# Setup laid anew and the last two normalisations by channel chunk in a four-layer convolution kernel

### What does this kernel compute?

```python
def _gn(v, G=32, eps=1e-05):
    B_, C_, H_, W_ = v.shape
    g = v.reshape(B_, G, C_ // G, H_, W_)
    m = jnp.mean(g, axis=(2, 3, 4), keepdims=True)
    s = jnp.var(g, axis=(2, 3, 4), keepdims=True)
    return ((g - m) / jnp.sqrt(s + eps)).reshape(v.shape)

def _L0_conv_ref(feature, conv_w, conv_b):        # 5x5 correlation of unit vectors, then a 1x1 layer
    norm = jnp.sqrt(jnp.sum(feature * feature, axis=1, keepdims=True))
    fn = feature / jnp.maximum(norm, EPS)
    fp = jnp.pad(fn, ((0, 0), (0, 0), (PAD, PAD), (PAD, PAD)))
    corr = jnp.stack([jnp.sum(fp[:, :, r:h + r, cc:w + cc] * fn, axis=1) for cc in range(K) for r in range(K)], axis=1)
    cat = jnp.concatenate([feature, corr], axis=1)
    return jax.nn.relu(jnp.einsum('oc,bchw->bohw', conv_w, cat) + conv_b[None, :, None, None])

def _L1_conv_ref(x, ...):                         # in-projection, conv of 3 taps, permuted selective scan
    xz = jax.nn.silu(jnp.einsum('oc,bchw->bohw', in_proj_w, x) + in_proj_b[None, :, None, None])
    x_ssm, res, gate = jnp.split(xz, 3, axis=1)
    xf = silu(depthwise_conv3(x_ssm) + dw_b)
    perm = argsort of a Mobius map of the grid, one per head
    dt, B_t, C_t = split of (dbc_w @ xf + dbc_b), gathered by perm
    y = selective_scan(xf gathered by perm, dt, A, B_t, C_t, D), gathered back
    y = y * jax.nn.silu(gate) + res
    return jax.nn.silu(jnp.einsum('oc,bchw->bohw', out_proj_w, y) + out_proj_b[None, :, None, None])

x = x + _L0_conv_ref(_gn(x), ...)                 # x is (8, 512, 32, 32), float32
x = x + _L1_conv_ref(_gn(x), ...)
x = x + (einsum('oi,nihw->nohw', w2, _gn(x)) + bias2)
x = x + (einsum('oi,nihw->nohw', w3, _gn(x)) + bias3)
```

### What was edited?

At the start the image is loaded ahead of all weights. L2's and L3's weights are loaded once L0's low parts are made, and in other buffers than before. The scores are computed in steps between the first splits and written per head. Scales are found in three exchanges (L0; the in-projection; L2 and L3) where there were two. The first normalisation no longer waits for the last weight loads. `rank_step` counts one of 16 steps of the ranks: two steps stand within L0, one among the second splits, five ahead of the conv's chunks, one ahead of dbc and seven where head 1's count stood. The ACT passes of L2's and L3's weights and their low parts move into the scan of image 0, and there ACT's fillers wait for the ranks, as the scores now lie in `res` and the room for comparing in `gate`. The passes of the in-projection's weights are spread over L0's units.

At the end, image 7 has its third and fourth normalisation by channel chunk: moments, group mean on PE, power and bias of one chunk at a time, each as soon as that chunk of the layer before is added, and L3's input lies in `buf_a`. The other images keep theirs. The arithmetic of the result is the same.

```diff
-        stage = {"L0": spare[:, 0:KC * C], "L2": flat(res)[:, KC * C:2 * KC * C], "L3": buf_b[:, 0:KC * C]}
-        in_stage = [flat(gate)[:, 0:3 * C], flat(gate)[:, 3 * C:6 * C], flat(res)[:, 0:3 * C], spare[:, 5 * C:8 * C]]
+        stage = {"L0": spare[:, 0:KC * C], "L2": spare[:, 0:KC * C], "L3": spare[:, KC * C:2 * KC * C]}
+        in_stage = [flat(gate)[:, 0:3 * C], flat(gate)[:, 3 * C:6 * C], buf_b[:, 0:3 * C], buf_b[:, 3 * C:6 * C]]
...
-        score_rows = (buf_b[:, KC * C:KC * C + HEADS * N], spare[:, 0:HEADS * N])
-        cmp_room = (rows[:, ROW_SPARE:ROW_SPARE + N // 2 + 2 * P], spare[:, HEADS * N:HEADS * N + N // 2 + 2 * P])
+        score_rows = [res[:, h, :] for h in range(HEADS)]
+        cmp_room = flat(gate)[:, 6 * C:6 * C + N // 2 + 2 * P]
...
+            for k in range(KC):
+                eng.dma_start(X[0][:, k, :], d["x"][0, k * P:(k + 1) * P, :]).then_inc(s["x_in"], 16)
             weights("L0")
-            eng.wait_ge(s["pad_zero"], 1)
-            eng.dma_start(bass.AP(d_norm.tensor, d_norm.offset, [[N + REACH, 2], [1, REACH]]), zero_pad).then_inc(s["pad_out"], 16)
-            eng.wait_ge(s["pad_out"], 16)
             eng.wait_ge(s["w_corrz"], 1)
             for r in range(3):
                 eng.dma_start(corr_stage[32 * r:32 * r + TAPS, :], d["wct"]).then_inc(s["w_in_L0"], 16)
-            for k in range(KC):
-                eng.dma_start(X[0][:, k, :], d["x"][0, k * P:(k + 1) * P, :]).then_inc(s["x_in"], 16)
             weights("in")
+            eng.wait_ge(s["pad_zero"], 1)
+            eng.dma_start(bass.AP(d_norm.tensor, d_norm.offset, [[N + REACH, 2], [1, REACH]]), zero_pad).then_inc(s["pad_out"], 16)
+            eng.dma_start(w_dbc[:, :, :], d["wdbct"].rearrange("(k p) o -> p k o", p=P)).then_inc(s["rest_in"], 16)
+            eng.dma_start(w_out[:, :, :], d["woutt"].rearrange("(k p) o -> p k o", p=P)).then_inc(s["rest_in"], 16)
+            eng.wait_ge(s["p_score"], SCORES)
+            for h in range(HEADS):
+                eng.dma_start(d_score[h], score_col[:, NT * h:NT * h + NT]).then_inc(s["score_out"], 16)
+            eng.wait_ge(s["score_out"], 16 * HEADS)
+            for h in range(HEADS):
+                eng.dma_start(score_rows[h], d_score[h].rearrange("p q -> (p q)").unsqueeze(0).broadcast_to([P, N])).then_inc(s[f"score_in{h}"], 16)
+            eng.wait_ge(s["w_lo_L0"], KC + 1)
             weights("L2")
             weights("L3")
-            eng.dma_start(w_dbc[:, :, :], d["wdbct"].rearrange("(k p) o -> p k o", p=P)).then_inc(s["par_in"], 16)
-            eng.dma_start(w_out[:, :, :], d["woutt"].rearrange("(k p) o -> p k o", p=P)).then_inc(s["par_in"], 16)
+            eng.wait_ge(s["pad_out"], 16)
...
+            in_low(0)
+            in_low(1)
+            l0_add(0, 0, 0)
+            in_low(2)
+            l0_add(0, 0, 2)
+            in_low(3)
+            l0_add(0, 0, 4)
+            l0_add(0, 0, 6)
...
+                if first:
+                    filler(3)
+                    rest_weights()
+                    filler(2)
+                    eng.wait_ge(s["p_rank"], HEADS)
+                    filler(4)
+                else:
+                    filler(9)
...
+                    for u in range(7):
                         out_evac(m, u)
-                for k in range(KC):
-                    normalize(m, 2, k, X[z])
-                if last:
+                    normalize(m, 2, 0, X[z], True)
+                    out_evac(m, 7)
+                    for k in range(1, KC):
+                        normalize(m, 2, k, X[z], True)
                     for k in range(KC):
-                        normalize(m, 3, k, X[z])
-                else:
+                        normalize(m, 3, k, X[z], True)
...
+            def chunk_moments(m, g, k, raw):
+                aggregate(m, g, k, raw)
+                mean, second, sq = (st[g][:, k:k + 1, j] for j in range(3))
+                wait(eng, f"gn_raw{g}", m, raw + 1)
+                TT(mean, mean, shift[:, g - 2, k:k + 1], ALU.subtract).then_inc(s[f"gn_stat{g}"], 1)
+                wait(eng, f"gn_stat{g}", m, 3 * k + 1)
+                TT(sq, mean, mean, ALU.mult).then_inc(s[f"gn_stat{g}"], 1)
+                wait(eng, f"gn_stat{g}", m, 3 * k + 2)
+                TT(second, second, sq, ALU.add).then_inc(s[f"gn_stat{g}"], 1)
+            def chunk_bias(m, g, k):
+                mean, second, sq, var, rs, off = (st[g][:, k:k + 1, j] for j in range(6))
+                wait(eng, f"gn_sum{g}", m, k + 1)
+                eng.tensor_copy(st[g][:, k, 0:2], gn_ps[g][:, k, :]).then_inc(s[f"gn_var{g}"], 1)
+                wait(eng, f"gn_var{g}", m, 4 * k + 1)
+                TT(sq, mean, mean, ALU.mult).then_inc(s[f"gn_var{g}"], 1)
+                wait(eng, f"gn_var{g}", m, 4 * k + 2)
+                STT(var, second, EPS, sq, ALU.add, ALU.subtract).then_inc(s[f"gn_var{g}"], 1)
+                TT(mean, mean, shift[:, g - 2, k:k + 1], ALU.add).then_inc(s[f"gn_var{g}"], 1)
+                wait(eng, f"gn_var{g}", m, 4 * k + 4)
+                wait(eng, f"gn_rstd{g}", m, k + 1)
+                STT(off, mean, -1.0, rs, ALU.mult, ALU.mult).then_inc(s[f"gn_bias{g}"], 1)
...
             input_stats(0, 0)
+            score_factors()
             variance(0, 0)
-            for n, (k, v) in enumerate(wchunks["L0"]):
-                eng.wait_ge(s["w_hi_L0"], n + 1)
-                low("L0", k, v).then_inc(s["w_lo_L0"], 1)
-            eng.wait_ge(s["w_hi_L0"], KC + 3)
-            STT(w_corr[64:96, :], corr_stage[64:96, :], par[64:96, SCL:SCL + 1], w_corr[64:96, :],
-                ALU.mult, ALU.subtract).then_inc(s["w_lo_L0"], 1)
+            maxima("L0", L0_VIEWS[0:2], 0)
             bias(0, 0)
+            maxima("L0", L0_VIEWS[2:5], 2)
+            eng.wait_ge(s["w_max"], 5)
+            eng.tensor_reduce(par[:, 44:45], wmax[:, 0:5], AX.X, ALU.max).then_inc(s["w_maxc"], 1)
+            scales(0, 1, 0)
             for k in range(KC):
                 split(0, 0, k)
-            def late_scales():
-                maxima("in", [v for _, v in wchunks["in"]], 5)
-                maxima("L2", [v for _, v in wchunks["L2"]], 9)
-                maxima("L3", [v for _, v in wchunks["L3"]], 13)
+                for n in range(4 * k, min(4 * k + 4, 14)):
+                    score_step(n)
...
+            def last_layers(m, z):
+                for u in range(8):
+                    if u == 7:
+                        split(m, 2, 0)
+                    out_unit(m, z, u)
+                    out_stats(m, z, u)
+                    if u >= KC:
+                        chunk_moments(m, 2, u - KC, u + 1 + u - KC)
+                    if u > KC:
+                        chunk_bias(m, 2, u - KC - 1)
+                split(m, 2, 1)
+                chunk_bias(m, 2, 3)
+                split(m, 2, 2)
+                split(m, 2, 3)
+                for u in range(8):
+                    add_unit(m, z, u, 2)
+                    l2_stats(m, z, u)
+                    if u % 2:
+                        chunk_moments(m, 3, u // 2, u + 1 + u // 2)
+                    if 4 <= u < 7:
+                        chunk_bias(m, 3, u - 4)
+                    if 5 <= u < 7:
+                        split(m, 3, u - 5, True)
+                chunk_bias(m, 3, 3)
+                split(m, 3, 2, True)
+                split(m, 3, 3, True)
+                for u in range(8):
+                    add_unit(m, z, u, 3)
...
+                if t == 1:
+                    low_l0()
+                    maxima("in", IN_VIEWS[0:1], 5)
+                if t == 3:
+                    maxima("in", IN_VIEWS[1:2], 6)
+                if t == 5:
                     largest(0, 0)
+                    maxima("in", IN_VIEWS[2:3], 7)
             diagonal_of(0, NT - 1)
             largest(0, 1)
+            maxima("in", IN_VIEWS[3:4], 8)
             norms_out(0)
-            late_scales()
-            count_ranks(0)
-            late_lows()
+            in_scales()
+            small_factors()
             corr_factors(0)
             corr_low(0, 0)
             corr_low(0, 1)
-            eng.wait_ge(s["w_lo_in"], KC)
-            for u in range(8):
-                l0_unit(0, 0, u)
-                if u > 2 and u % 2:
-                    aggregate(0, 1, u // 2 - 1)
+            maxima("L2", [v for _, v in wchunks["L2"]], 9)
+            l0_unit(0, 0, 0)
+            l0_unit(0, 0, 1)
+            ranks(1)
+            l0_unit(0, 0, 2)
+            l0_unit(0, 0, 3)
+            aggregate(0, 1, 0)
+            maxima("L3", [v for _, v in wchunks["L3"]], 13)
+            rest_scales()
+            l0_unit(0, 0, 4)
+            l0_unit(0, 0, 5)
+            aggregate(0, 1, 1)
+            ranks(1)
+            l0_unit(0, 0, 6)
+            l0_unit(0, 0, 7)
+            aggregate(0, 1, 2)
             aggregate(0, 1, KC - 1)
             moments(0, 1)
             variance(0, 1)
             bias(0, 1)
             for k in range(KC):
```

(114 more changed lines are left out.)

283 lines of the change are left out of this document (127 added, 156 removed).

### Where does the old version spend its time?

How to read it: one execution, slowest core, us unless ns; L and a number is a source line. 1 busy time by engine, 2 the same in 40 slices (tenths; PEclk the granted TensorE clock), 3 DMA queues, 4 the chain that set the end, 5 groups by cost and what they waited for, 6 DMA issues and landing times.

```text
span 1924.2 us, 23528 instructions
## 1 busy us (share of the span) xinstructions
PE 1734.3 (90%) x8558; PEld 948.2 (49%) x8558; DVE 1092.5 (57%) x2115; ACT 859.8 (45%) x1045; POOL 413.3 (21%) x419
## 2 busy tenths in 40 slices
PE   0639899999999999999999999999999999999977
PEld 0315455455545555455454565454554555545533
DVE  4664747535765358544675257654475356753544
ACT  3335424554344634455334544346245553445431
POOL 0210330223110330113301322103301132113310
PEclk9859999999999999999999999999999999999988
DMA  6200231113211231013311232012410133112201
GB/s 238 58 1 8 92 126 36 44 37 102 91 34 44 94 128 29 23 44 109 108 37 44 72 94 78 19 45 94 132 37 22 43 101 104 37 44 94 72 17 44
DMA packets 120455, 128.61 MB, mean 67 GB/s; under 512 B 51715, under 2 KB 100931, under 8 KB 120078
## 3 DMA queue, kind: packets, MB, share of 16 engines
q1 hardware_dynamic: 105998, 90.58, 15.0%
q0 software_dynamic: 12288, 34.68, 5.5%
q10 hardware_dynamic: 2048, 1.76, 0.3%
HBM read 66.99 MB, written 60.01 MB: 66 GB/s over the span
## 4 chain that ended last, share of the span: by engine, by line
PE 55%; DVE 13%; issue 11%; ACT 8%; DMA 7%; POOL 3%; SPq 2%; DVEq 0%; POOLq 0%; ACTq 0%
PE bank L1278 53%; DMA rows<-d_scan 3%; POOL d_scan L416 3%; ACT buf_a L508 2%; ACT work L511 2%; DVE bn L783 2%; DMA x_odd<-in_x 1%; DMA d_scan<-rows,rank 1%; ACT work L543 1%; DMA x_even<-in_x 1%; PE bank L1413 1%; DVE mv L1176 1%; DVE gate L1066 1%; DMA w_out<-in_woutt 1%; SPq L293 1%
## 5 line engine op out<-in xcount | busy, mean ns | idle before, releaser
L1278 PE MATMUL bank<-buf_a,win_hi 128*128 128x512 f16 x1536 | 460.7, 382 | 11.3 <-DVE buf_a L829 8.1
L1278 PE MATMUL bank<-buf_b,w_hi 128*128 128x512 f16 x1024 | 307.8, 383 | 18.3 <-DVE buf_b L829 17.4
L1278 PE MATMUL bank<-buf_a,win_lo 128*128 128x512 f16 x768 | 293.1, 382 | 0.0
L1278 PEld LDWEIGHTS bank<-buf_a,win_hi 128*128 128x128 f16 x1536 | 149.0, 98 | 200.6 <-issue 26.6
L1278 PE MATMUL bank<-gate,w_out 128*128 128x512 f32 x512 | 230.3, 598 | 9.7 <-DVE gate L1068 9.7
L416 POOL DMA_INDIRECT d_scan<-rows,rank x128 | 125.7, 982 | 357.1 <-DVE rows L1044 310.7
L1278 PE MATMUL bank<-buf_b,w_lo 128*128 128x512 f16 x512 | 195.7, 382 | 0.0
L1278 PEld LDWEIGHTS bank<-buf_b,w_hi 128*128 128x128 f16 x1024 | 100.1, 99 | 138.4 <-DVE buf_b L829 19.2
L433 POOL DMA_INDIRECT rows<-d_y,rank x128 | 124.8, 975 | 146.7 <-DMA d_y<-buf_b 106.0
L1278 PE MATMUL bank<-buf_a,w_hi 128*128 128x512 f16 x512 | 155.0, 385 | 0.0
L1278 PEld LDWEIGHTS bank<-gate,w_out 128*128 128x128 f32 x512 | 94.0, 191 | 114.1 <-issue 98.9
(11 more groups left out here) (226 smaller groups left out, 2771.7 us busy)
## 6 DMA issues: line engine op xcount, KB each, us to landing
rows<-d_scan SPq DMA_DIRECT2D x16, 1092.0 KB, 5.8
d_y<-buf_b SPq DMA_DIRECT2D x64, 256.0 KB, 2.1
d_gram<-rows SPq DMA_DIRECT2D x32, 260.0 KB, 2.6
x_even<-in_x SPq DMA_DIRECT2D x16, 512.0 KB, 5.4
x_odd<-in_x SPq DMA_DIRECT2D x16, 512.0 KB, 5.1
out_x<-x_even SPq DMA_DIRECT2D x16, 512.0 KB, 2.9
out_x<-x_odd SPq DMA_DIRECT2D x16, 512.0 KB, 2.6
rows<-d_norm SPq DMA_DIRECT2D x8, 532.0 KB, 3.9
```

The source lines that it names most:

```text
L1278: return eng.matmul(out, lhsT, rhs, start=start, stop=stop, skip_group_check=True, **kw)
```

### What were the times without the change?

| | |
|---|---|
| median of 3 runs | 1927.8 us (1924.85 to 1931.48) |
| profiled execution, its own time | 1925.98 us, span 1924.2 us |
| busy, PE | 1734.3 us (90%) |
| busy, DVE | 1092.5 us (57%) |
| busy, ACT | 859.8 us (45%) |
| busy, POOL | 413.3 us (21%) |

### What did the forecast say?

Where one image stands alone, chains of DVE, ACT and DMA set the time while PE waits; in between PE is nearly full. 1927.8 - 27 (start) - 19 (end) = 1882 us, range 1866 to 1899 us in 8 of 10 cases.

### Did it help?

Change in run time: -2.5%.

The changed kernel takes 1877.78 us (median of 4 runs, 1875.71 to 1882.92) against 1927.42 us for the kernel before; the ratio is 0.9749, 95% interval 0.9724 to 0.9774. That is 2.5% or 49.6 us less. The profiled execution is the slowest of the four (1882.92 us, span 1881.1 us); the others have spans of 1873.9 to 1876.1 us.

What follows compares the result with a forecast made beforehand.

Steps and rivals of the forecast that it cites:

- 27 us from the start of image 0: Setup of image 0: earlier first normalisation and rank block off the chain, less later give-back, save 27 us net.
- 19 us from the end of image 7: Last two normalisations of image 7: chunking them cuts PE's 18.5 us of waits and the lowered clock, 19 us net.
- The earlier first normalisation: Start of image 0: image loaded first, so statistics about 15 us earlier and Gram products some 17 us earlier.
- ACT's start: First normalisation of image 0: ACT was put to begin near 16 us, against 38.0 us before.
- the score steps: First splits of image 0: score steps share DVE with the splits, holding the Gram products' gain to some 17 us.
- 28 us block of ranks: Ahead of the correlation, 81.2 to 109.5 us: DVE's count of head 0's ranks leaves this chain, 28 us.
- the trip of the norms through DRAM: Ahead of the correlation: it then has to wait for its own round trip through DRAM, estimated at 8 us.
- three rank steps (8.4 us): Inside L0 of image 0: three of head 0's rank steps come back, about 2.8 us each.
- The forecast giving back later: After the in-projection: rank steps ahead of conv and dbc, L2/L3 low parts and waiting fillers return 3 to 4 us.
- 2 us of waiting: End of image 7: PE wait left at each of the two last normalisations after chunking, 2 us each.
- clock term: End of image 7: PE's lowered clock after the normalisation waits, worth about 2.5 us each time, would go.
- The other side: Image 0 and end: spread work delays row_ready and fillers, chunk operations cost what they hide; about 1934 us, slower 0.02.

### Why the prediction's time held and its parts did not

The forecast was 1882 us, with 27 us from the start of image 0 and 19 us from the end of image 7. Measured are 1877.8 us. The sum came out near by luck: the start brought more than forecast and the end less, and the two errors cancel.

**Main cause.** Most of the gain is in the setup. With the end put back as before and the setup new, the kernel took 1889.9 us against 1924.8 us, 34.9 us less. By the trace, the in-projection of image 0 starts 35.2 us earlier. The largest single part is the spreading of head 0's eight rank steps: with them as one block again ahead of the correlation, the in-projection started 15.3 us later and the kernel took 1895.0 us, a ratio of 0.9847 instead of 0.9749. The second part is the first normalisation, which starts the Gram products 13.4 us earlier (35.07 instead of 48.51 us). The remaining 6.5 us are a difference, and no kernel measured them alone. By the timelines they are weight work: it left DVE's chain ahead of the correlation, and most of what that saved came back within L0.

**The earlier first normalisation was right in kind and too large by 4 us.** Forecast were statistics 15 us earlier and Gram products 17 us earlier; it was 11.2 and 13.4 us. Two terms behind this missed by more. ACT's start was put near 16 us and came at 24.1 us: it had its bias at 19.95 us but stood until 23.92 us behind a tiny load, a_col, that it awaits first. And the score steps, which share DVE with the splits, were charged about 5 us (16 us for ACT, Gram products 17 us before 48.5), but from ACT's start to the Gram products it took 10.9 us, and 10.5 us in the kernel before. Putting back the wait for the last weight loads cost 3.0 us there and 4.6 us at the in-projection, so the delay was not taken up further on.

**What left the chain was counted too small.** The prediction took only the 28 us block of ranks out. By the timeline of the kernel before, the DVE chain ahead of the correlation also held the largest values of three weights and their exchange (66.9 to 81.2 us, 14.3 us, in which PE waited 12.0 us) and the low parts of L2 and L3 (109.6 to 114.9 us, 5.3 us):

```profile
66.92 3.39 DVE L750 TENSOR_REDUCE wmax<-gate 128x1 f32<-128x1536 f32 x2
...
78.72 0.37 PE L1284 MATMUL bank<-cst,par 128*3 128x128 f32 x1 [12.04 <-DVE par L861]
...
109.57 2.73 DVE L773 SCALAR_TENSOR_TENSOR w_lo<-res,par,w_hi 128x512 f16<-128x512 f32 x4
112.22 2.73 DVE L773 SCALAR_TENSOR_TENSOR w_lo<-buf_b,par,w_hi 128x512 f16<-128x512 f32 x4
```

They left this place as well. The forecast's own terms put the shift product 37 us earlier (17 and 28 us, less 8 us for the trip of the norms through DRAM). It came 49.2 us earlier, though DVE then waits 8.7 us for that trip.

**What came back in L0 was more than the forecast left room for, and other work.** The forecast took 14 us off 17 and 28 to get 31 us at the in-projection. Its terms do not add up to that: three rank steps (8.4 us) and the trip through DRAM (8 us) are 16.4 us already, and the two sets of largest values and the third exchange had no price. With 8 us for the trip, 6 us were left for L0. L0 alone gave back 14.0 us; that this is the number of the forecast is chance, as the 14 there held the trip too. So 12 us too few ahead of L0 and 8 us too few within it make the 31 us look close to the 35.2 us measured. The work was another too. With the steps taken out of L0, its stretch stayed at 38.1 us (37.9 with them), and with the weight work taken out it fell to 27.2 us. The timeline shows two places of that time: the third exchange, for which PE stood 9.3 us ahead of L0's last unit, and an add of DVE, which waits for POOL's add behind POOL's low part and is then held up itself beside the next one (changed kernel):

```profile
76.44 3.21 POOL L475 TENSOR_TENSOR win_lo<-buf_b,win_hi 128x1536 f16<-128x1536 f32 x1 [3.24 <-ACT win_hi L541]
79.61 1.32 POOL L400 TENSOR_TENSOR x_even<-x_even,work 128x512 f32<-128x512 f32 x1
80.88 3.09 POOL L475 TENSOR_TENSOR win_lo<-buf_b,win_hi 128x1536 f16<-128x1536 f32 x1
```

```profile
77.83 1.99 DVE L997 SCALAR_TENSOR_TENSOR gate<-res,md,gate 128x128 f32<-128x128 f32 x1
...
80.96 3.56 DVE L1067 TENSOR_TENSOR x_even<-x_even,work 128x512 f32<-128x512 f32 x1 [0.83 <-POOL x_even L400]
```

No kernel took the exchange, the passes of ACT and the low parts out one by one. The rank steps sat in waits that were there anyway. In the kernel with the weight work out of L0, the same three steps cost 3.3 us.

**The forecast giving back later did not come.** 3 to 4 us were expected from the rank steps in the conv, the low parts and the fillers that wait for the ranks. ACT does wait 5.1 us for the ranks and PE 4.8 us for ACT there. But head 1's scatter still starts 38.9 us earlier, more than the in-projection. Seven steps are left at this place instead of eight, which at 2.8 us a step is most of the 3.7 us; no kernel separates it.

**The end brought 9.9 us, not 19.** The forecast left 2 us of waiting at each of the two normalisations and added 2.5 us each for a clock that would no longer fall. PE's waits fell from 18.5 to 7.8 us instead of to 4. They now come from an engine that the sum had not charged: DVE does 57.4 us of work in these 89 us, 7.6 us more than before in 99 us, in one order that PE has to follow. PE waited 2.1 us for a copy of a chunk's mean, and 1.4 us for an add before a bank was free. With the statistics cut to 16 columns, which takes 0.5 us off each of 16 operations of DVE, the stretch shrank from 89.0 to 82.5 us, and the waits for the copy and for the moments all but vanished. The clock term of the forecast also failed in the changed kernel. The granted clock of the stretch rose from 0.90 to 0.96, but PE's busy time did not fall (80.3 and 80.9 us): waits of 2 us are still followed by some microseconds at the lower level, about as many as before (4.2 and 4.4 us here, 5.8 and 3.4 us in the kernel before). The matmuls after such a wait show it (changed kernel, PE, two or more per row):

```profile
1825.79 0.75 PE L1424 MATMUL bank<-buf_b,w_hi 128*128 128x512 f16 x2 [2.01 <-DVE buf_b L902]
...
1826.76 1.06 PE L1424 MATMUL bank<-buf_b,w_hi 128*128 128x512 f16 x2
...
1830.66 0.60 PE L1424 MATMUL bank<-buf_b,w_hi 128*128 128x512 f16 x2 [0.30 <-DVE buf_b L902]
```

1.06 us for two is the clock at 1.2 GHz, 0.60 us that at 2.4 GHz. With the statistics cut, no wait of PE there was longer than 1.6 us, the granted clock was 1.00, and PE was busy for 77.3 us. So 3.6 us of the 5 us of the clock term did come in that kernel, with waits shorter than the 2 us that the forecast left.

**The other side** was that the spread work would be paid for later, at 1934 us. From head 1's first scatter to DVE's first product with the gate of the last image it takes 1613.1 us in the kernel before and 1618.8 us in the changed one, but 1613.1 us in the kernel with the end put back, which has the same middle. So the 5.7 us are within the scatter of single executions, and no payback shows there. The traces do not exclude one of a few microseconds, but the whole time does not call for it: 38.9 us at head 1's scatter and 9.9 us at the end are 48.8 us, and the medians differ by 49.6 us.

### What carries over to other kernels?

When a block of work is moved off a chain, list everything on the same engine between the two ends of the wait, not only the largest block: here 20 us of smaller work left with the 28. Work moved into a stage costs what it delays on the engine that ends that stage; the same three steps cost next to nothing or 3.3 us, depending on what else stood there. Cutting a reduction into chunks hides a wait only as long as the engine that does the small operations has room, so its busy time in that stretch belongs in the sum, and its order of work decides which of the small waits remain.

### What did the runs show of the hardware?

Small DVE operations were held up until a POOL operation ended. In the kernel with the weight work ahead of the correlation, a TENSOR_SCALAR of 128x2 took 3.02 us instead of 0.17, and its end fell within 0.05 us of the end of a POOL TENSOR_TENSOR of 3.1 us. In the changed kernel a SCALAR_TENSOR_TENSOR of 128x128 took 1.99 us and an add of 128x512 took 3.56 us while POOL made low parts (76.4 to 84.0 us); alone they take 0.44 and 0.69 us. In the block of ranks of the kernel before, a SCALAR_TENSOR_TENSOR of that size took up to 2.77 us at the same time as POOL's low parts. That block took 28.5 us there, and 21.0 us in the kernel in which POOL's low parts had ended before it began. The Trainium skill, "SBUF — State Buffer", section "Who interferes with whom", has it that DVE and GpSimd contend for one shared port pair as an exclusive lock, which some DVE forms take and others do not. The traces agree: bn_stats and TENSOR_REDUCE next to these rows kept their usual time.

Small loads landed later in the changed kernel. The load of 17 KB into bdbc_sb took 4.3 us from issue to landing in the kernel before and 13.9 us in the changed one, and the 4 KB load of mob 5.6 and 7.9 us; nothing in these loads was changed, only the order and the timing of the large ones. In the kernel before, all loads together moved 42 GB/s between 7.5 and 9.75 us, and 306 GB/s in the changed kernel. The Trainium skill, "DMA: Bandwidth & Descriptors", section "Queues, rings and completion order", says that each DMA engine takes turns between its queues by packets. No run here separates that from other causes.

The time of a kernel's middle scatters by up to 10 us between executions of equal code: from head 1's first scatter to DVE's first product with the last image's gate, the traces of the seven kernels with the new setup, which have this part in common, give 1612.6 to 1622.5 us. A change of 3 us is hard to tell from the whole time, but it can be told from the trace of its stretch.
